# Grouping the 49 node blocks of a graph kernel's last stage from the back instead of from the front

## The chip, the cores and the metric

The kernel runs on one core of a Trainium2 chip. The metric is the device time of one execution in microseconds, as the median of several. Five engines work side by side: TensorE (PE, with its weight loads as PEld), VectorE (DVE), ScalarE (ACT), GpSimd (POOL) and SyncE (SP), which only issues transfers here.

## What is computed

A graph block on 6250 nodes of width 256: a graph convolution and a linear attention are added to `x`, and then a mixture of four experts whose router is a graph attention. Only the last part lies in the stage that is changed:

```python
e = leaky_relu(a_src[src] + a_dst[dst])          # per edge and head
ee = exp(e - segment_max(e, dst)[dst])
alpha = ee / (segment_sum(ee, dst)[dst] + 1e-16)
agg = segment_sum(h[src] * alpha, dst) + b_gat
scores = layernorm(agg, ln_gamma, ln_beta).reshape(M, HEADS, 4).mean(1)
w = softmax(top_k(scores, 2))                     # gate of the two chosen experts
for ei in range(4):
    hh = gelu(x @ W1[ei] + b1[ei])
    out = out + g[..., None] * (hh @ W2[ei] + b2[ei])
```

## The kernel before

The 6250 nodes lie in 49 blocks of 128, numbered 0 to 48 (the last has 106 rows). The stage before has sorted the edges by target node. The last stage (from line 1534) runs over these blocks and over 49 chunks of sorted edge slots, 2048 slots each, and takes roughly the last third of the time. Each engine has its own program, and semaphores join them.

POOL gathers the router rows of each chunk with 16 indirect transfers (line 1624), one for each 128 slots. SP stores a finished chunk to a table in memory (line 1595). In the middle of chunk c, before its ninth gather, POOL issues one further indirect transfer (line 1632) for node block c - 2: up to 40 consecutive rows of the table for each of its 128 nodes, into one of two buffers. After the last chunk it issues those of blocks 47 and 48, which wait for the last store of SP.

The blocks are worked on in groups of W = 2: group m was blocks 2m and 2m + 1, so there were 24 pairs and then block 48 alone as group 24. For each group DVE runs one chain of some 45 dependent instructions over all its blocks at once. It copies the own rows and builds a slot mask (lines 1738 to 1740); waits until the gathers of every block of the group have landed; makes the scores (1742 to 1747, after which ACT takes the exponential, 1699); multiplies (1751) and sums (1753) the rows; and works out the gates (to line 1794, with a root and an exponential on ACT, 1701 and 1703). Then, block by block, four instructions of line 1799 add the gated expert outputs to the result, and SP stores the block (line 1590, in block order, and in its program between the chunk stores).

PE computes the hidden layer of a group ahead of need (`hidden(m+1)` ahead of `outputs(m)`, lines 1655 and 1670). ACT applies the activation of group m + 2 (line 1691) after the last exponential of group m. The expert outputs of a block (line 1670, with the bias matmuls of line 1668) are written to one of two PSUM slots, b % 2, so PE may write block b only when line 1799 is through with block b - 2. POOL may refill a buffer of gathered rows only when DVE has summed the group two before.

Of the kernel before, what the change touches and what calls it, by code (L numbers as in the profile page):

```python
# [27 lines left out]
P = 128  # L28
# [61 lines left out]
def build(nc, x, src, dst, gnn_w, gnn_b, w_qkv, w_out, b_out, w_gat, att_src, att_dst, b_gat,  # L90
# [3 lines left out]
    NB = -(-N // P)  # L94
    NP = NB * P
    LAST = N - (NB - 1) * P
    KD = D // P
    INNER = w_out.shape[1]
    DH = 64
    HM = INNER // DH  # L100
    NE, _, FF = w1.shape
    FT = FF // P
    HT = NE * FT
# [46 lines left out]
    def sem(name):  # L150
        live.append(nc.alloc_semaphore(name=name))
        return live[-1]
# [14 lines left out]
    with top:  # L167
# [1108 lines left out]
        XT = sb(top, "x1n_cols", [P, KD, NP])  # L1276
# [257 lines left out]
        W = 2  # L1534
        PAIRS = (NB + W - 1) // W
        SL1 = RK + 1
        width = lambda m: min(W, NB - m * W)
        with ExitStack() as st:
            w1s = sb(st, "w1_sb", [P, KD, NE, FF])
            w2s = sb(st, "w2_sb", [P, HT, D])  # L1540
# [28 lines left out]
            n_used, h_ps, hid_ok, y_ps, done, o_out = sem("node_used"), sem("hidden_ps"), sem("hidden_ok"), sem("expert_ps"), sem("mixed"), sem("mixed_out")  # L1569
# [33 lines left out]
            @block.gpsimd  # L1603
            def _(pool):
                nc.gpsimd.iota(kio[:, :], pattern=[[1, SL1]], base=0, channel_multiplier=0, allow_small_or_imprecise_dtypes=True).then_inc(kio_ok, 1)
                nc.gpsimd.memset(tri[:, :, :, :], 1.0).then_inc(tri_z, 1)
                pool.wait_ge(tri_z, 1)

                nc.gpsimd.affine_select(out=tri[:, 0, :, :], in_=tri[:, 0, :, :], compare_op=ALU.is_gt, fill=0.0,
                                        base=0, pattern=[[-1, NE], [1, NE]], channel_multiplier=0).then_inc(tri_ok, 1)  # L1610
                nc.gpsimd.affine_select(out=tri[:, 1, :, :], in_=tri[:, 1, :, :], compare_op=ALU.is_gt, fill=0.0,
                                        base=0, pattern=[[1, NE], [-1, NE]], channel_multiplier=0).then_inc(tri_ok, 1)

                def gather_chunk(c):
                    q = c % 3
                    if c < 2:
                        pool.wait_ge(ix_in[c], 16)
                    if c >= 3:
                        pool.wait_ge(outs[q], 16 * (c // 3))
                    for j in range(CT):  # L1620

                        if j == CT // 2 and c >= 2:
                            gather_nodes(c - 2)
                        nc.gpsimd.indirect_dma_start(row_buf[:, q, j, :], None, TAB, bass.IndirectOffsetOnAxis(ap=ix[:, c, j:j + 1], axis=0)).then_inc(got[q], 16)  # L1624

                def gather_nodes(b):
                    m, i = b // W, b % W
                    need = min(b + 1, CHUNKS - 1)
                    pool.wait_ge(outs[need % 3], 16 * (need // 3 + 1))
                    if m >= 2 and i == 0:  # L1630
                        pool.wait_ge(n_used, m - 1)
                    nc.gpsimd.indirect_dma_start(nodes[:, m % 2, i, 0:RK * PAY], None, GD[0:(need + 1) * ROWS, :], bass.IndirectOffsetOnAxis(ap=rsi2[:, b:b + 1], axis=0)).then_inc(n_in[m % 2], 16)  # L1632

                for c in range(CHUNKS):
                    gather_chunk(c)
                for b in range(CHUNKS - 2, NB):
                    gather_nodes(b)

            @block.tensor
            def _(pe):  # L1640
                pe.wait_ge(w_in, 16 * (NE + 5))
                nc.tensor.transpose(py[:, 0, 0:HT], b1r[:, :], ident[0:HT, 0:HT]).then_inc(b1_ps, 1)
                pe.wait_ge(b1_ok, 1)
                pe.wait_ge(b2_ch, 9)
                pe.wait_ge(one_ok, 1)

                def hidden(m):
                    n = width(m) * P
                    for g in range(HT // 2):
                        G = m * (HT // 2) + g  # L1650
                        if G >= 4:
                            pe.wait_ge(hid_ok, 2 * (G - 3))
                        for t in (2 * g, 2 * g + 1):
                            for k in range(KD):
                                mm = nc.tensor.matmul(phid[:, g % 4, (t % 2) * W * P:(t % 2) * W * P + n], w1s[:, k, t // FT, (t % FT) * P:(t % FT + 1) * P],  # L1655
                                                      XT[:, k, m * W * P:m * W * P + n], start=k == 0, stop=k == KD - 1)
                        mm.then_inc(h_ps, 1)

                def outputs(m):
                    pe.wait_ge(hid_ok, HT * (m + 1))  # L1660
                    for i in range(width(m)):
                        b = m * W + i
                        if b >= 2:
                            pe.wait_ge(done, NE * (b - 1))
                        for e in range(NE):
                            y_ = py[:, b % 2, e * D:(e + 1) * D]
                            if e % 2 == 0:
                                nc.tensor.matmul(py[:, b % 2, e * D:(e + 2) * D], oneb[:, :], b2p[:, e * D:(e + 2) * D], start=True, stop=False, skip_group_check=True)
                            for t in range(FT):
                                mm = nc.tensor.matmul(y_, hid[:, m % 2, e * FT + t, i * P:(i + 1) * P], w2s[:, e * FT + t, :], start=False, stop=t == FT - 1, skip_group_check=True)  # L1670
                        mm.then_inc(y_ps, 1)

                hidden(0)
                for m in range(PAIRS):
                    if m + 1 < PAIRS:
                        hidden(m + 1)
                    outputs(m)

            @block.scalar
            def _(act):  # L1680
                act.wait_ge(b1_ps, 1)
                nc.scalar.copy(b1c[:, :], py[:, 0, 0:HT]).then_inc(b1_ok, 1)
                act.wait_ge(b1_ok, 1)

                def gelu(m):
                    n = width(m) * P
                    for t in range(HT):
                        act.wait_ge(h_ps, m * (HT // 2) + t // 2 + 1)
                        if m >= 2 and t == 0:
                            act.wait_ge(y_ps, W * (m - 1))  # L1690
                        nc.scalar.activation(hid[:, m % 2, t, 0:n], phid[:, t // 2 % 4, (t % 2) * W * P:(t % 2) * W * P + n], ACT.Gelu, bias=b1c[:, t:t + 1]).then_inc(hid_ok, 1)  # L1691

                gelu(0)
                gelu(1)
                for m in range(PAIRS):
                    w = width(m)
                    rows = nodes[:, m % 2, 0:w, :].rearrange("p b (k c) -> p b k c", c=PAY)
                    act.wait_ge(a_z, m + 1)
                    nc.scalar.activation(rows[:, :, :, GW:PAY], sc[:, 0:w, :, :], ACT.Exp).then_inc(a_e, 1)  # L1699
                    act.wait_ge(q_at, m + 1)  # L1700
                    nc.scalar.activation(v[:, 3, 0:w], v[:, 2, 0:w], ACT.Sqrt).then_inc(q_ok, 1)  # L1701
                    act.wait_ge(g_at, m + 1)
                    nc.scalar.activation(es[:, 1, 0:w, :], es[:, 0, 0:w, :], ACT.Exp).then_inc(g_ok, 1)
                    if m + 2 < PAIRS:
                        gelu(m + 2)

            @block.vector
            def _(dve):
# [18 lines left out]
                link = chain(dve, ch, 0, None)  # L1727
                for m in range(PAIRS):
                    w, q = width(m), m % 2
                    blk = slice(m * W, m * W + w)  # L1730
                    rows = nodes[:, q, 0:w, :].rearrange("p b (k c) -> p b k c", c=PAY)
                    s_ = sc[:, 0:w, :, :]
                    wide = lambda t, n: t.unsqueeze(len(t.shape)).to_broadcast([*t.shape, n])
# [59 lines left out]
                    link(nc.vector.reciprocal(v_(2), v_(1)))  # L1793
                    link(TT(g_, g_, wide(v_(2), NE), ALU.mult))
                    for i in range(w):
                        b = m * W + i
                        dve.wait_ge(y_ps, b + 1)
                        for e in range(NE):
                            nc.vector.scalar_tensor_tensor(out=X[:, b, :], in0=py[:, b % 2, e * D:(e + 1) * D], scalar=gate[:, b, e:e + 1], in1=X[:, b, :],  # L1799
                                                           op0=ALU.mult, op1=ALU.add).then_inc(done, 1)  # L1800
                            dve.wait_ge(done, NE * b + e + 1)
# [27 lines left out]
```

## Time and profile before

| | us |
|---|---|
| median of 3 runs | 3139.54 |
| lowest, highest | 3134.06, 3142.44 |
| the profiled execution: time of the run | 3134.58 |
| the profiled execution: span of the trace | 3132.5 |

In the profiled execution the span is the time from the first to the last instruction, so 2.08 us of the run lie outside it. Over the whole span PE is busy for 72%, POOL for 67%, DVE for 62% and ACT for 30%. These are averages over stages of very different kinds, so the rows below are of the last stage alone, and above all of its last 60 us. Starts of instructions are in us from the start of the span.

### The profile page before, as it was taken

The page shows a single profiled execution, that of the slowest core. Times are in us where ns is not written, and L with a number is a line of the kernel's source. Part 1 is how long each engine was busy: PE and PEld are TensorE (multiplying, and loading weights), DVE is VectorE, ACT ScalarE, POOL GpSimd, SP SyncE. Part 2 cuts the span into 40 slices and gives each one's busy share as a digit, 9 for nine tenths or more (in the row PEclk, how much of TensorE's full clock was granted, in tenths as well). Part 3 has the DMA queues.
Part 4 walks back from the last instruction along what each step waited for, and adds up shares of the span by engine and source line. Part 5 has one row for each costly group of instructions (what it writes and reads, how often), then busy time and mean ns, then how long its engine had stood idle before and what let it go on. Part 6 is the DMA issues. An engine that isn't in the chain of part 4 may idle for free. (4 is left out here: it accounts for less than half of the span.)

```text
span 3132.5 us, 52136 instructions
## 1 busy us (share of the span) xinstructions
PE 2265.6 (72%) x16304; PEld 1720.5 (55%) x16304; DVE 1953.2 (62%) x4256; ACT 927.4 (30%) x1591; POOL 2085.0 (67%) x2078
## 2 busy tenths in 40 slices
PE   2878853888888888888884977077766677666764
PEld 1444442556655565556563867066655566555653
DVE  7787787988888888888863347023344433443345
ACT  1433302333333333333320122032233222322232
POOL 0124361777777777777776777677777777777773
PEclk7999955899999999999996995588888888888887
DMA  6512321111111111111115220311222222222221
GB/s 200 177 34 77 54 40 17 39 39 28 41 37 37 31 37 39 36 37 31 41 26 132 81 54 3 62 31 35 44 39 40 39 40 40 42 41 39 40 39 44
DMA packets 192729, 155.22 MB, mean 50 GB/s; under 512 B 95283, under 2 KB 166964, under 8 KB 192455
## 3 DMA queue, kind: packets, MB, share of 16 engines
q1 hardware_dynamic: 116135, 102.10, 12.9%
q0 software_dynamic: 67264, 43.20, 8.1%
q10 hardware_dynamic: 9216, 8.58, 0.9%
q8 instruction: 50, 0.82, 0.1%
q14 instruction: 64, 0.52, 0.1%
HBM read 121.73 MB, written 40.04 MB: 52 GB/s over the span
## 5 line engine op out<-in xcount | busy, mean ns | idle before, releaser
L1013 POOL DMA_INDIRECT router_src_sorted<-edge_src,edge_place x768 | 859.2, 1119 | 268.0 <-issue 247.3
L1624 POOL DMA_INDIRECT gather_rows<-router_table,gather_index x784 | 768.2, 980 | 240.0 <-issue 238.8
L1222 PE MATMUL ps_sums<-x_parts,counts 128*128 128x512 f16 x2450 | 632.0, 398 | 1.7 <-DVE sums L1125 1.7
L1655 PE MATMUL ps_hidden<-x1n_cols,w_sb 128*128 128x256 f32 (+1 forms) x1600 | 399.3, 414 | 306.5 <-ACT hidden L1691 300.4
L1655 PEld LDWEIGHTS ps_hidden<-x1n_cols,w_sb 128*128 128x128 f32 x1600 | 333.9, 214 | 368.1 <-ACT hidden L1691 309.4
L1173 ACT CAST counts<-ps_counts 128x800 f16<-128x800 f32 x400 | 329.6, 825 | 506.5 <-PE ps_counts L1210 504.4
L1222 PEld LDWEIGHTS ps_sums<-x_parts,counts 128*128 128x128 f16 x2450 | 313.9, 142 | 153.2 <-issue 31.7
L1742 DVE TENSOR_TENSOR slot_scores<-node_rows,slot_mask 128x328 f32<-128x328 f32 (+1 forms) x25 | 12.6, 503 | 586.8 <-DMA node_rows<-router_rows_sorted,router_starts 586.8
L1670 PE MATMUL ps_expert_out<-w_sb,hidden 128*128 128x256 f32 x1568 | 357.1, 381 | 0.0
L1210 PE MATMUL ps_counts<-high_onehot,low_onehot 128*128 128x100 bf16 x3200 | 225.4, 217 | 180.8 <-DVE high_onehot L62 177.7
L1670 PEld LDWEIGHTS ps_expert_out<-w_sb,hidden 128*128 128x128 f32 x1568 | 299.5, 191 | 50.9
L1013 POOL DMA_INDIRECT router_src_sorted<-attention x256 | 255.6, 998 | 99.0 <-issue 83.1
L1210 PEld LDWEIGHTS ps_counts<-high_onehot,low_onehot 128*128 128x128 bf16 x3200 | 182.9, 103 | 225.8 <-issue 170.1
L62 DVE TENSOR_TENSOR low_onehot<-src_low,low_ids 128x2048 bf16<-128x2048 bf16 x200 | 249.5, 1248 | 12.7 <-issue 2.5
L62 DVE TENSOR_TENSOR high_onehot<-src_high,low_ids 64x800 bf16<-64x800 bf16 x400 | 226.5, 566 | 6.3
L1691 ACT ACTIVATE hidden<-ps_hidden,b_cols 128x256 f32<-128x256 f32 (+1 forms) x400 | 158.6, 475 | 117.8 <-PE ps_hidden L1655 117.5
L639 PE MATMUL ps_kv<-wkv_cols,work 128*128 128x512 f32 x392 | 185.8, 619 | 0.0
L1699 ACT ACTIVATE node_rows<-slot_scores 128x328 f32<-128x328 f32 (+1 forms) x25 | 11.8, 471 | 487.3 <-DVE slot_scores L1747 487.3
L1189 ACT ACTIVATE places<-ps_places 128x441 f16<-128x441 f32 x128 | 69.2, 541 | 209.3 <-PE ps_places L1236 209.3
L362 POOL COPY x_parts<-x_parts_stage 128x512 f16<-128x512 f16 x49 | 30.2, 617 | 150.8 <-ACT x_parts_stage L579 150.8
L1236 PE MATMUL ps_places<-dst_high_onehot_s,dst_low_onehot_s 128*128 128x392 f16 (+7 forms) x1024 | 126.4, 266 | 0.0
L1236 PEld LDWEIGHTS ps_places<-dst_high_onehot_s,dst_low_onehot_s 128*128 128x128 f16 x1024 | 97.1, 100 | 51.5 <-issue 2.8
(302 smaller groups left out, 3647.8 us busy)
## 6 DMA issues: line engine op xcount, KB each, us to landing
dst_low_spread<-router_dst_low SPq DMA_DIRECT2D x128, 256.0 KB
gather_rows<-router_table,gather_index POOLq DMA_INDIRECT x784, 2.4
router_src_sorted<-edge_src,edge_place POOLq DMA_INDIRECT x768
router_rows_sorted<-gather_rows SPq DMA_DIRECT2D x49, 160.0 KB, 1.7
neighbour_sum<-sums SPq DMA_DIRECT2D x50, 128.0 KB, 2.8
xn_table<-x_rows SPq DMA_DIRECT2D x7, 896.0 KB
x_rows<-x_padded ACTq DMA_DIRECT2D x7, 896.0 KB, 13.5
neigh_rows<-neighbour_sum SPq DMA_DIRECT2D x49, 128.0 KB
```

The lines of the kernel that those rows point to most:

```text
L62: return nc.vector.tensor_tensor(out.rearrange("p n (w t) -> p n w t", t=2), ids.unsqueeze(2).to_broadcast([p, n, w // 2, 2]), iota.rearra ...
L639: mm = nc.tensor.matmul(pkv[:, q, half * INNER:(half + 1) * INNER], xc_[:, q, k * P:(k + 1) * P], wkv[:, k, half * INNER:(half + 1) * INNE ...
L1013: nc.gpsimd.indirect_dma_start(SL, bass.IndirectOffsetOnAxis(ap=at_, axis=0), what, None, bounds_check=CHUNKS * ROWS - 1, oob_is_err=False ...
L1173: nc.scalar.copy(at[:, q, g * G:(g + 1) * G, :].rearrange("p (k a) b -> p k (a b)", k=2), pb[:, g % 2, :, 0:G * HB]).then_inc(s["cnt_ok"], 1)
L1189: nc.scalar.activation(cp[:, q, :], pc[:, 0:(J + 1) * NB], ACT.Copy, scale=PLACE).then_inc(r["cp"], 1)
L1210: mm = nc.tensor.matmul(pb[:, g % 2, i // (G // 2), w:w + 2 * HB], ohl[:, u, c, :], ohh[:, u, c, :], start=True, stop=True)
L1222: mm = nc.tensor.matmul(pm[:, j, :], at[:, q, :, j * HB + k], xhl[:, k, :], start=k == 0, stop=k == NB - 1)
L1236: mm = nc.tensor.matmul(pc[:, (j + 1) * NB:(J + 1) * NB].rearrange("p (a b) -> p a b", b=NB), dlo[:, q, j, :], dhi[:, q, j:j + 1, 0:NB].to ...
L1624: nc.gpsimd.indirect_dma_start(row_buf[:, q, j, :], None, TAB, bass.IndirectOffsetOnAxis(ap=ix[:, c, j:j + 1], axis=0)).then_inc(got[q], 16)
L1655: mm = nc.tensor.matmul(phid[:, g % 4, (t % 2) * W * P:(t % 2) * W * P + n], w1s[:, k, t // FT, (t % FT) * P:(t % FT + 1) * P], XT[:, k, m ...
L1670: mm = nc.tensor.matmul(y_, hid[:, m % 2, e * FT + t, i * P:(i + 1) * P], w2s[:, e * FT + t, :], start=False, stop=t == FT - 1, skip_group ...
L1691: nc.scalar.activation(hid[:, m % 2, t, 0:n], phid[:, t // 2 % 4, (t % 2) * W * P:(t % 2) * W * P + n], ACT.Gelu, bias=b1c[:, t:t + 1]).th ...
```

## The change

The odd block goes from the back to the front. Group 0 is block 0 alone; group m from 1 to 24 is blocks 2m - 1 and 2m; the last group is the pair 47 and 48. There are still 25 groups. The order in which POOL gathers, SP stores and DVE adds the blocks is the same; what moves is which blocks share one chain on DVE, one hidden layer on PE and one activation on ACT.

```diff
-        width = lambda m: min(W, NB - m * W)
+        SHORT = PAIRS * W - NB
+        first = lambda m: max(0, m * W - SHORT)
+        width = lambda m: first(m + 1) - first(m)
...
-                    m, i = b // W, b % W
+                    m = (b + SHORT) // W
+                    i = b - first(m)
...
-                                                      XT[:, k, m * W * P:m * W * P + n], start=k == 0, stop=k == KD - 1)
+                                                      XT[:, k, first(m) * P:first(m) * P + n], start=k == 0, stop=k == KD - 1)
...
-                        b = m * W + i
+                        b = first(m) + i
...
-                            act.wait_ge(y_ps, W * (m - 1))
+                            act.wait_ge(y_ps, first(m - 1))
...
-                    blk = slice(m * W, m * W + w)
+                    blk = slice(first(m), first(m) + w)
...
-                        b = m * W + i
+                        b = first(m) + i
```

## Rows read from the trace of the kernel before

**Rows 1.** Chain that ended last: start us, us, engine, instruction; its end.

```profile
3086.64 3.20 issue
3090.07 4.26 DMA node_rows<-router_rows_sorted,router_starts
...
3117.40 1.78 DVE node_sums L1753
```

**Rows 2.** Busy time by stretch, about one pair of blocks in mid-stage.

```profile
core 0: us, PE busy (x) PEld busy (x) DVE busy (x) ACT busy (x) POOL busy (x), PEclk, DMA share, GB/s
2500.00:2544.00 44.00, 31.14 (x132) 26.24 (x132) 18.01 (x50) 12.41 (x23) 33.63 (x35) 0.85 0.22 41
```

**Rows 3.** Waits of DVE from 2100 us on: waiter, releaser, us in total, times, longest.

```profile
DVE slot_scores L1742 <- DMA node_rows<-router_rows_sorted,router_starts: 536.3, 23, 24.7
```

**Rows 4.** Timeline, early in the stage: POOL's node gathers, and one pair's start on DVE.

```profile
2070.91 0.95 POOL L1632 DMA_INDIRECT node_rows<-router_rows_sorted,router_starts  x1 [0.31 <-issue]
...
2092.17 0.95 POOL L1632 DMA_INDIRECT node_rows<-router_rows_sorted,router_starts  x1 [0.30 <-issue]
...
2096.08 0.50 DVE L1742 TENSOR_TENSOR slot_scores<-node_rows,slot_mask 128x328 f32<-128x328 f32 x1 [50.48 <-DMA node_rows<-router_rows_sorted,router_starts]
...
2099.55 1.52 DVE L1751 TENSOR_TENSOR node_rows<-node_rows 128x1312 f32<-128x1312 f32 x1 [0.54 <-ACT node_rows L1699]
2099.68 2.21 POOL L1624 DMA_INDIRECT gather_rows<-router_table,gather_index  x1 [0.31 <-issue]
```

**Rows 5.** Timeline, last pair that runs beside POOL's gathers: blocks 44 and 45.

```profile
3054.23 0.95 POOL L1632 DMA_INDIRECT node_rows<-router_rows_sorted,router_starts  x1 [0.31 <-issue]
...
3058.29 0.50 DVE L1742 TENSOR_TENSOR slot_scores<-node_rows,slot_mask 128x328 f32<-128x328 f32 x1 [22.59 <-DMA node_rows<-router_rows_sorted,router_starts]
...
3075.68 0.95 POOL L1632 DMA_INDIRECT node_rows<-router_rows_sorted,router_starts  x1 [0.31 <-issue]
...
3077.57 0.32 DVE L1738 COPY node_rows<-router_rows 128x40 f32<-128x40 f32 x1
...
3078.20 0.22 DVE L1740 TENSOR_SCALAR slot_mask<-slot_mask 128x82 f32<-128x82 f32 x1
```

**Rows 6.** Timeline, last POOL gathers and the last pair, blocks 46 and 47.

```profile
3091.32 0.94 POOL L1632 DMA_INDIRECT node_rows<-router_rows_sorted,router_starts  x1 [0.30 <-issue]
3094.42 0.50 DVE L1742 TENSOR_TENSOR slot_scores<-node_rows,slot_mask 128x328 f32<-128x328 f32 x1 [16.00 <-DMA node_rows<-router_rows_sorted,router_starts]
...
3109.40 4.12 DVE L1799 SCALAR_TENSOR_TENSOR x_rows<-ps_expert_out,gates,x_rows 128x256 f32<-128x256 f32 x8
```

**Rows 7.** Timeline, DVE on block 48 alone, to its last instruction.

```profile
3113.55 0.18 DVE L1738 COPY node_rows<-router_rows 128x20 f32<-128x20 f32 x1
...
3116.53 0.84 DVE L1751 TENSOR_TENSOR node_rows<-node_rows 128x656 f32<-128x656 f32 x1 [0.41 <-ACT node_rows L1699]
...
3125.45 2.04 DVE L1799 SCALAR_TENSOR_TENSOR x_rows<-ps_expert_out,gates,x_rows 128x256 f32<-128x256 f32 x4
```

**Rows 8.** All node gathers (line 1632): time from issue to landing, min/median/max.

```profile
DMA to landing us min/median/max: 3.5/3.8/5.1
```

**Rows 9.** Timeline, PE's expert outputs of block 48, after its last idle time.

```profile
3111.59 0.59 PE L1668 MATMUL ps_expert_out<-b_rows,ones_rows 65*128 65x512 bf16 x1 [18.31 <-DVE x_rows L1799]
3111.97 6.26 PE L1670 MATMUL ps_expert_out<-w_sb,hidden 128*128 128x256 f32 x16
3118.28 3.62 PE L1670 MATMUL ps_expert_out<-w_sb,hidden 128*128 128x256 f32 x16
```

**Rows 10.** Busy time by stretch, as in rows 2: last gathers, then PE's clock as block 48's matmuls run.

```profile
3090.00:3093.00 3.00, 3.00 (x16) 2.53 (x14) 0.00 (x0) 0.00 (x0) 1.89 (x2) 1.00 0.85 235
...
3111.50:3115.00 3.50, 3.41 (x9) 2.69 (x10) 3.19 (x10) 0.00 (x0) 0.00 (x0) 0.50 0.24 80
3115.00:3118.00 3.00, 3.00 (x10) 2.40 (x9) 2.49 (x5) 1.62 (x2) 0.00 (x0) 0.62 0.00 0
3118.00:3122.00 4.00, 3.90 (x19) 3.04 (x16) 3.32 (x14) 0.51 (x2) 0.00 (x0) 1.00 0.00 0
```

## The prediction, written before the changed kernel was run

> **What bounds the kernel now.** I read the chain that ended last first, from its end backwards. The reader is to see two regimes. In the last 40 us [rows 1] the chain is a store of SP (an issue gap of 3.20 us), one gather that lands after 4.26 us, and then DVE to the end. Ahead of that it is POOL alone, gather after gather. Next I read the busy time by stretch: in 44 us, about one pair, POOL is busy for 33.63 us, the rest being gaps of 0.3 us between its instructions, DVE for 18.01, PE for 31.14, ACT for 12.41 [rows 2]. The waits of DVE confirm it: 23 waits for node gathers, 536.3 us in all [rows 3]. So in mid-stage POOL sets the pace and DVE has more than 23 us to spare in each pair. After POOL's last gather the roles turn, and each us of DVE counts. The last two timelines show that DVE does 46 and 47 as one pair from 3094.42 [rows 6] and block 48 alone from 3113.55 to 3127.49 [rows 7]. 5.01 us more pass to the end of the span, 3132.5: the last store.
>
> **The front of the stage.** Block 0 now makes a group of its own. Its gather is issued at 2070.91, block 1's at 2092.17 [rows 4]; DVE waited 50.48 us for the first pair, so a single block's chain fits ahead of the second group and costs DVE nothing on the path. What could cost is POOL's pace. Two node gathers without a pair's work between them are 21.26 us apart [rows 4]. From block 0's gather to block 46's, at 3075.68 [rows 5], there are 46 such steps, 977.96 us, but 1004.77 passed: 26.81 us too many, 1.17 for each of the 23 pairs that DVE worked on in that time. One source is in sight: a gather that starts 0.13 us into the multiply of line 1751 takes 2.21 us and not 0.95 [rows 4]. After the change 22 pairs and one single block stand ahead of block 46's gather. 22 by 1.17 is 25.64. The single block's multiply takes 0.84 us where a pair's takes 1.52 [rows 4, 7], so I take 0.7 for it, with 0 and 1.17 as ends. The sum is 26.3, 0.5 less than before. How a multiply meets a gather varies by as much, so I take 0 for this term, with -1.2 and +1.0 as ends.
>
> The Trainium skill (SBUF — State Buffer, "Who interferes with whom") has a DVE instruction with two SBUF inputs contend with a GpSimd instruction that reads SBUF, and lets the order of issue decide who blocks. The stretched gather agrees: 2099.55 + 1.52 + 0.95 = 2102.02, and it ended at 2101.89. If by that rule every gather came first, DVE would wait instead and POOL would win back most of the 26.3 us; that is the third rival below.
>
> **The tail.** The new group 23 is 45 and 46. It no longer waits for block 47, whose gather needs the last chunk stored. Step by step:
> 1. Block 46's gather is issued at 3075.68 [rows 5].
> 2. To DVE's line 1742: 3.91 us early in the stage, 4.06 late [rows 4, 5]; I take 4.0, with 3.8 and 5.0 from the median and maximum of all landings as ends [rows 8]. DVE starts at 3079.7. It is free: the pair before ends a whole pair's pitch earlier.
> 3. A pair from line 1742 to the next group's line 1738: 3058.29 to 3077.57, 19.28 us beside POOL [rows 5]; 3094.42 to 3113.55, 19.13, alone [rows 6, 7]. I take 19.2: 3098.9.
> 4. The next group's lines 1738 to 1740 end 0.85 us after they begin [rows 5]: 3099.75.
> 5. Group 24, 47 and 48, is a pair: 19.1 us, 3118.85. Before, DVE ended at 3127.49.
> 6. The last store: 5.01 us as before. Block 47's store now leaves only about 2.1 us ahead of it and could share its engines. In a dense stretch the chip moved 235 GB/s [rows 10], so its 131 kB are worth 0.56 us: I take 0, with 0.6 as the upper end.
>
> The span ends at 3123.86, a gain of 8.64 us. Read otherwise: DVE's last stretch of work starts 14.7 us earlier, at 3079.7 instead of 3094.42, but is 6.1 us longer, as two pairs (39.15) follow one another where a pair and a single block did (33.07). With the ends of steps 1, 2 and 6 the gain is 6.0 to 10.1.
>
> **What must hide.** POOL's gather of 48 has to land before 3099.75, as the last group waits for it now; before, a pair went ahead without it. It was issued at 3091.32 [rows 6]; one more multiply, that of 45 and 46, at about 3083, now meets POOL ahead of it, so 1.2 us later, 3092.5. With block 47's 4.26 us [rows 1] it lands at 3096.8: 3 us of cover. On PE, the outputs of 47 wait for DVE to finish 45, at 3098.9 - 2.06 = 3096.85, those of 48 for 46. PE has then been idle for some 20 us, much as it is now before block 48 (18.31). There the first half took 6.29 us with its bias matmul, 3111.56 to 3117.85, the second 3.62 after a gap of 0.05 [rows 9], and the clock was granted at 0.50, then 0.62, then 1.00 [rows 10], that is 1.2 GHz first and 2.4 GHz in the end. Four halves at 6.29 + 3 by 3.67 are 17.3: 47 is ready at 3106.8 and wanted at 3114.75, 48 is ready at 3114.2 and wanted at 3116.8. Hidden, by 2.6 us. The hidden layer and activations of 47 and 48 come after group 22's exponential, one block step (21 us) earlier than block 48's did, so they are no limit. The SP queue holds the same stores in the same order; before block 45's it waits longer, but the last chunk's store stands ahead of it.
>
> **Rivals.**
> - *TensorE stays at 1.2 GHz for both last blocks.* Four halves at 6.29 end at 3122.0; block 48's additions (2.04) and the store bring 3129.1, a gain of 3.4 us: 3136.1. For it speaks the idle time, against it that the clock was at 1.00 within 6.5 us of the restart [rows 10]. Chance 0.08. The Trainium skill (TensorE: Matmul & The Clock Gate, "Seeing it yourself") reports the clock stuck low far longer than here; no run here shows it.
> - *The last gather lands late.* The pair 47 and 48 waits for two transfers that leave 1.25 us apart, when 0.85 of the DMA engines' time is taken [rows 10]. Each us of landing above 7.2 us costs one: at 15.9 us the kernel is level with before, at 25.3 us 0.3% slower, 3149 for the median. For it: this wait is new, and no row shows when block 48's rows came. Against it: the longest of 49 landings took 5.1 us [rows 8]. Chance 0.03, a slower kernel.
> - *DVE does not meet POOL as before.* If the multiplies fall into POOL's gaps, the pace of the stage gains up to the 26 us; half of that gives 3118 for the median. Against it: the distance from gather to multiply stays. Chance 0.04.
> - *The groups do not move as told,* some index keeping the old grouping: no change, 3139.5, chance 0.02; in the diff every use of m * W has become `first(m)`.
> - *The chain above,* 3130.9, chance 0.83.
>
> **How the numbers follow.** The profiled run took 3134.58 us, 2.08 outside its span; less 8.64 it is 3125.9. The median of the three runs is 5 us above the profiled one, 3139.54; I carry the gain over: 3130.9. Its range of 6.0 to 10.1 gives 3129.4 to 3133.5; the three runs spread over 8.4 us, so either median can lie off by some 4 us: 3125.5 to 3137.5. That holds the clock case too, and leaves out the other three. A measurement can tell about 0.3%, 9.4 us, from no change. The forecast gain lies 0.8 us under it; with the terms' ends and the spread I give 0.39 of the forecast's chance to the far side: 0.32, and with the third rival 0.36 for faster. The rest of the forecast, 0.51, the clock case and the unchanged grouping make 0.61; late landing 0.03.
>
> **What would show it.** After: line 1742 of the last-but-one group starts near 3079.7, while POOL still gathers; line 1738 of the last group follows without a wait, and so does line 1742. Line 1799 ends near 3118.9. PE is idle for 20 us ahead of block 47's outputs and 48's are ready before line 1799 asks. A wait of line 1742 for a gather, or of 1799 for PE, in the last pair would show steps 4 or 5 wrong; block 46's gather off 3075.7 by more than 1.2 us, step 1.

## The result and the profile after

| | before | after |
|---|---|---|
| median of 10 runs each, us | 3136.36 | 3126.93 |
| lowest, highest | 3128.38, 3143.53 | 3121.96, 3135.37 |
| profiled execution, span | 3132.5 | 3120.0 |

The ratio is 0.9962 with a 95% interval of 0.9948 to 0.9976: the kernel became faster by 0.38%, between 7.5 and 16.3 us. (The two medians alone differ by 9.4 us, a ratio of 0.9970, inside this interval.) The predicted time, 3130.9, is 4 us above the median and the range holds it; 3.2 of these 4 us come from the kernel before, whose median was 3139.54 over three runs and is 3136.36 over ten. But the forecast put its largest chance on a difference that a measurement cannot tell from none, and this one can.

The lines that answer to [rows 1] and [rows 4 to 9] follow; the change moved line 1738 to 1742, 1742 to 1746, 1751 to 1755, 1799 to 1803, 1632 to 1636, 1624 to 1627. First the end of the chain that ended last in the changed kernel (start us, us, engine, instruction):

```profile
3060.57 0.95 POOL gather_rows L1627
3071.80 3.87 DMA node_rows<-router_rows_sorted,router_starts
3079.17 1.53 DVE node_rows L1755
3080.73 3.37 DVE node_sums L1757
3099.32 1.53 DVE node_rows L1755
3100.88 3.40 DVE node_sums L1757
```

The store of SP and the wait for it (the gap of 3.20 us and the gather at 3090.07 in [rows 1]) are gone from the chain. It now turns from POOL to DVE at block 46's gather, 3071.80, and goes through two pairs on DVE (lines 1755 and 1757 appear twice). The timeline of the changed kernel, at the front of the stage and in its tail:

```profile
2070.29 0.95 POOL L1636 DMA_INDIRECT node_rows<-router_rows_sorted,router_starts  x1 [0.30 <-issue]
...
2076.38 0.84 DVE L1755 TENSOR_TENSOR node_rows<-node_rows 128x656 f32<-128x656 f32 x1 [0.41 <-ACT node_rows L1703]
2076.53 1.50 POOL L1627 DMA_INDIRECT gather_rows<-router_table,gather_index  x1 [0.30 <-issue]
...
2092.08 0.95 POOL L1636 DMA_INDIRECT node_rows<-router_rows_sorted,router_starts  x1 [0.30 <-issue]
...
3071.80 0.94 POOL L1636 DMA_INDIRECT node_rows<-router_rows_sorted,router_starts  x1 [0.30 <-issue]
3075.76 0.50 DVE L1746 TENSOR_TENSOR slot_scores<-node_rows,slot_mask 128x328 f32<-128x328 f32 x1 [23.70 <-DMA node_rows<-router_rows_sorted,router_starts]
...
3088.63 0.95 POOL L1636 DMA_INDIRECT node_rows<-router_rows_sorted,router_starts  x1 [0.30 <-issue]
3091.02 4.12 DVE L1803 SCALAR_TENSOR_TENSOR x_rows<-ps_expert_out,gates,x_rows 128x256 f32<-128x256 f32 x8
3093.21 0.58 PE L1672 MATMUL ps_expert_out<-b_rows,ones_rows 65*128 65x512 bf16 x1 [21.68 <-DVE x_rows L1803]
3093.59 5.10 PE L1674 MATMUL ps_expert_out<-w_sb,hidden 128*128 128x256 f32 x16
3095.18 0.18 DVE L1742 COPY node_rows<-router_rows 128x40 f32<-128x40 f32 x1
3095.91 0.50 DVE L1746 TENSOR_TENSOR slot_scores<-node_rows,slot_mask 128x328 f32<-128x328 f32 x1
3098.75 3.62 PE L1674 MATMUL ps_expert_out<-w_sb,hidden 128*128 128x256 f32 x16
...
3106.10 3.62 PE L1674 MATMUL ps_expert_out<-w_sb,hidden 128*128 128x256 f32 x16
3110.92 4.12 DVE L1803 SCALAR_TENSOR_TENSOR x_rows<-ps_expert_out,gates,x_rows 128x256 f32<-128x256 f32 x8
```

The last pair's line 1746, at 3095.91, carries no wait: DVE goes from one pair straight into the next. PE's busy time and granted clock (the last three numbers are PEclk, DMA share and GB/s) while it makes the last two blocks' outputs:

```profile
3093.00:3098.00 5.00, 4.79 (x15) 3.92 (x16) 4.62 (x12) 0.00 (x0) 0.00 (x0) 0.64 0.15 52
3098.00:3110.00 12.00, 11.71 (x55) 9.67 (x53) 10.29 (x30) 3.45 (x5) 0.00 (x0) 1.00 0.00 1
```

In the two profiled executions the 12.5 us divide into three: block 0's gather comes 0.6 us earlier (2070.91, now 2070.29), the stretch from it to block 46's gather is 3.3 us shorter (1004.77, now 1001.51), and from block 46's gather to the end it is 8.6 us shorter (56.82, now 48.20). The last part is the prediction's sum, 8.64. The middle one was put at 0, with 1.2 us as the most it could gain. So the question for the experiments is whether the front belongs to the change.

### The profile page after: what moved, and what is told of

Read it like the earlier page. It is cut to its first block and busy times, and to the rows that moved or that the text cites. A ratio compares the mean times of both kernels' runs of the same rounds, so it can differ in the third digit from the quotient of the medians.

```text
span 3120.0 us, 52135 instructions
## 1 busy us (share of the span) xinstructions
PE 2265.0 (73%) x16304; PEld 1720.4 (55%) x16304; DVE 1955.5 (63%) x4256; ACT 926.5 (30%) x1591; POOL 2080.7 (67%) x2078
## 5 line engine op out<-in xcount | busy, mean ns | idle before, releaser
L1746 DVE TENSOR_TENSOR slot_scores<-node_rows,slot_mask 128x328 f32<-128x328 f32 (+1 forms) x25 | 12.5, 500 | 576.0 <-DMA node_rows<-router_rows_sorted,router_starts 575.9
```

## The experiments

Theory: the gain is the tail's alone, as DVE starts the last two groups behind block 46's gather; the front differs between executions of any kernel. Rivals: the single block at the front makes POOL faster; the end is set by the last gather, or by PE, and not by DVE's two chains.

**The two kernels again.** Neither is edited.

> The kernel before, unchanged. Theory (the whole gain lies behind block 46's gather, the rest of the difference between the two profiles is scatter between executions): from block 46's gather to the end of the span 56.8 us as before, within 0.7; from block 0's gather to block 46's anything from 1000 to 1006 us, since it differs between executions of one kernel; ratio to before 1.000, within 0.002. Rival (the change also shortens the front of the stage by 3 us): 1004.8 us again from block 0's gather to block 46's, within 0.7.

> The changed kernel, unchanged. Theory (tail alone): from block 46's gather to the end 48.2 us, within 0.7, and a gain of 8.6 us, ratio 0.997; from block 0's gather to block 46's it lies no more than 1.2 us below the repeated kernel before, on average. Rival (the front gains too): 1001.5 us again, 3 us less than the kernel before on the same chip, and a gain of 12 us, ratio 0.996.

**The odd block elsewhere.**

```diff
-        SHORT = PAIRS * W - NB
-        first = lambda m: max(0, m * W - SHORT)
+        ALONE = 24
+        first = lambda m: m * W - int(m * W > ALONE)
...
-                    m = (b + SHORT) // W
+                    m = (b + int(b > ALONE)) // W
```

> The odd block in the middle: pairs up to 22 and 23, block 24 alone, then pairs to 47 and 48. The tail is that of the changed kernel. Theory (tail alone; 22 pairs and one single block meet POOL, wherever the single one stands): 48.2 us from block 46's gather to the end, the same time as the changed kernel from block 0's gather to block 46's, ratio 0.997. Rival (block 0 alone is what lets POOL run faster): the tail at 48.2, but block 46's gather 3 us later than in the changed kernel; ratio 0.998.

The same edit with `ALONE = 46`:

> The odd block between the last two pairs: 44 and 45, then 46 alone, then 47 and 48. Theory (the tail of the changed kernel is two whole pair chains on DVE behind block 46's gather): 46's chain takes 14.2 us from 4.0 us after its gather, so DVE is free 18.2 us after it; block 48's gather leaves 16.8 us after it and lands 4.1 us later, so now that gather sets the last pair's start, at 20.9, and with 24.1 us more the end is 45.0 us after block 46's gather: 11.8 us less than before, 3.2 less than the changed kernel; ratio 0.9962. Rival (the tail is set by the last gather already, not by DVE): 48.2 us as in the changed kernel, ratio 0.997. Rival (TensorE's lower clock delays block 48's outputs): a wait of the last pair's line 1803 for PE.

All times below come from the timelines in the same way. A step is the time between two node gathers with no pair's work between them; the excess is what the 46 steps from block 0's gather to block 46's took beyond that; the tail runs from block 46's gather to the end of the span. The ratio is to the kernel before on the same chip.

| kernel | step | block 0 to 46 | excess | tail | ratio, 95% interval |
|---|---|---|---|---|---|
| before | 21.26 | 1004.77 | 26.8 | 56.82 | |
| before again | 21.27 | 1002.08 | 23.7 | 56.68 | 1.0000, 0.9987 to 1.0013 |
| after | 21.22 | 1001.51 | 25.4 | 48.20 | 0.9962, 0.9948 to 0.9976 |
| after again | 21.22 | 1000.71 | 24.6 | 47.81 | 0.9974, 0.9961 to 0.9987 |
| block 24 alone | 21.27 | 1003.49 | 25.1 | 47.97 | 0.9967, 0.9955 to 0.9980 |
| block 46 alone | 21.27 | 1001.76 | 23.3 | 44.82 | 0.9950, 0.9933 to 0.9967 |

The tail is 56.8 and 56.7 us with the old grouping, 48.2, 47.8 and 48.0 with the last two pairs behind block 46's gather, wherever the single block stands. So the tail goes with the grouping behind block 46's gather. With block 46 alone it is 44.8, where 45.0 was expected. These rows of that kernel's timeline show why:

```profile
3084.08 0.95 POOL L1636 DMA_INDIRECT node_rows<-router_rows_sorted,router_starts  x1 [0.30 <-issue]
...
3088.15 0.33 DVE L1746 TENSOR_TENSOR slot_scores<-node_rows,slot_mask 128x164 f32<-128x164 f32 x1 [2.60 <-DMA node_rows<-router_rows_sorted,router_starts]
...
3092.61 0.84 DVE L1755 TENSOR_TENSOR node_rows<-node_rows 128x656 f32<-128x656 f32 x1 [2.56 <-ACT node_rows L1703]
...
3100.15 0.95 POOL L1636 DMA_INDIRECT node_rows<-router_rows_sorted,router_starts  x1 [0.31 <-issue]
...
3101.58 2.04 DVE L1803 SCALAR_TENSOR_TENSOR x_rows<-ps_expert_out,gates,x_rows 128x256 f32<-128x256 f32 x4
3103.66 0.18 DVE L1742 COPY node_rows<-router_rows 128x40 f32<-128x40 f32 x1
...
3104.77 0.50 DVE L1746 TENSOR_TENSOR slot_scores<-node_rows,slot_mask 128x328 f32<-128x328 f32 x1 [0.40 <-DMA node_rows<-router_rows_sorted,router_starts]
...
3119.78 4.12 DVE L1803 SCALAR_TENSOR_TENSOR x_rows<-ps_expert_out,gates,x_rows 128x256 f32<-128x256 f32 x8
```

Block 46's chain takes 15.5 us (3088.15 to 3103.66) where a pair's takes 19.4. It was expected to take 14.2, but its multiply waited 2.56 us for ACT instead of 0.41 as in [rows 7]: ACT was at the last group's activations until 3090.93. Counted from block 46's gather, DVE is free 3.8 us earlier than in the changed kernel and the end comes 3.4 us earlier; the other 0.40 us is the wait for block 48's gather. So in the changed kernel it is DVE's two chains that set the end, not the last gather. DVE never waits for PE in this tail, so the second rival falls too. The last gather left 16.1 us after block 46's (16.8 expected) and took 4.62 us to reach DVE (3100.15 to 3104.77; 4.1 expected), so the 45.0 came near partly by luck. By whole runs this kernel is not clearly told from the changed one: the intervals overlap.

**What sets the front.** The step is 21.22 us in both profiles of the changed kernel and 21.26 to 21.27 in the others. It is not the grouping's work: the pace differs by 2.6 ns for each gather (1.2484 against 1.2510 us from one to the next) from the stage's first one on, 50 us ahead of the first group. I supposed that the position of the built program matters and put one idle instruction on ScalarE.

```diff
+                act.nop(nofuse=True)
                 act.wait_ge(b1_ps, 1)
```

> The changed kernel with one idle instruction more on ScalarE, ahead of its first wait in the last stage. Each undisturbed gather of the stage came 1.248 us after the one before in both profiles of the changed kernel and 1.251 us in the four of the other kernels, from the first gather on. Theory 1 (the position of the built program matters, and the changed kernel has one instruction less in all): 1.251 here, 21.27 us for a step, and 2.2 us more in the stage. Theory 2 (the grouping itself makes it): 1.248 and 21.22. Both: 48 us from block 46's gather to the end.

> The changed kernel with one idle instruction more on ScalarE again, now timed. Its gathers follow one another at 1.251 us as in the kernel before. Theory (the change itself gains 8.7 us, all behind block 46's gather; the 2 us of faster gathers belong to the built program): ratio to before 0.9972, some 2 us less gain than the changed kernel. Rival (the gain has a further part in the stages before): ratio 0.9965 or less with the same tail of 48 us.

The same edit in the kernel before, and with block 46 alone:

> The kernel before with the same idle instruction more on ScalarE. Theory (the pace of the gathers goes with the built program): the pace is one of the two, 1.248 or 1.251 us, whichever; at 1.251 the ratio to before is 1.000, at 1.248 it is 0.9993 with a stage 2.2 us shorter. Rival (1.248 goes with the new grouping alone): 1.251. Both: 56.8 us from block 46's gather to the end.

> Block 46 alone between the last two pairs, with the idle instruction. Theory: 44.8 us from block 46's gather to the end as without it, 12 us less than before and 3.2 less than the changed kernel: ratio 0.9962 at a pace of 1.251 us for a gather, 0.9955 at 1.248.

| kernel | step | block 0 to 46 | excess | tail | ratio, 95% interval |
|---|---|---|---|---|---|
| after, idle instruction, first | 21.26 | 1002.99 | 25.0 | 47.91 | |
| after, idle instruction, timed | 21.22 | 1002.34 | 26.2 | 48.27 | 0.9966, 0.9953 to 0.9979 |
| before, idle instruction | 21.22 | 1000.25 | 24.1 | 56.60 | 1.0002, 0.9991 to 1.0013 |
| block 46 alone, idle instruction | 21.22 | 1001.21 | 25.1 | 45.12 | 0.9962, 0.9948 to 0.9976 |

The first execution bore the supposition out, and the second refuted it: the very same program had the step of 21.26 in one execution and 21.22 in another. These are two of its steps, first the one execution, then the other, in the timelines:

```profile
2395.34 0.94 POOL L1636 DMA_INDIRECT node_rows<-router_rows_sorted,router_starts  x1 [0.30 <-issue]
2416.60 0.95 POOL L1636 DMA_INDIRECT node_rows<-router_rows_sorted,router_starts  x1 [0.30 <-issue]
```

```profile
2404.79 0.94 POOL L1636 DMA_INDIRECT node_rows<-router_rows_sorted,router_starts  x1 [0.30 <-issue]
2426.01 0.94 POOL L1636 DMA_INDIRECT node_rows<-router_rows_sorted,router_starts  x1 [0.30 <-issue]
```

The two executions ran on different chips. But the chip alone does not choose the pace either: the first four kernels of the experiments ran on one chip and show both steps, and the kernel before with the idle instruction has 21.22 with the old grouping. So POOL's pace has two values that go neither with the grouping nor with the program alone; what chooses one stays open. The difference is worth 0.04 us by 46, 2 us. For the timed idle instruction the expected ratio, 0.9972, supposed the slower pace; 0.9966 decides nothing between its theory and its rival. Over all profiles the time from block 0's gather to block 46's is 1002.4 us on average with the old grouping (three) and 1001.9 with the new one (four): the front gains nothing that these show, as the old grouping's three lie 4.5 us apart.

**What POOL loses to DVE.** The multiply was taken out, and then every block made a group of its own. Each of these two kernels was executed once, so the traces are read and not the times.

```diff
-                    link(TT(hv, hv, wide(flat[:, :, GW:PAY], NE), ALU.mult))
```

> The changed kernel without the instruction of line 1755 (the rows are summed without their attention weights). Theory (POOL's lost time in mid-stage comes from this multiply): from block 0's gather to block 46's no more than 2 us above 46 steps of 21.2 us, so some 976 to 978 us where the changed kernel took 1001; no gather of the stage's pairs takes more than 1.3 us; the tail from block 46's gather is two multiplies shorter, 45.0 us. Rival (the loss comes from the other instructions of DVE that read two inputs, or from transfers): more than half of the 25 us stays.

```diff
-        PAIRS = (NB + W - 1) // W
+        PAIRS = NB
...
+        first = lambda m: m
...
+                    m = b
```

> 49 groups of one block. It prices a single block's chain and its cost to POOL. Theory (a chain is mostly fixed cost; POOL loses 0.7 us to a single block's multiply and 1.17 to a pair's): each step from one node gather to the next takes 21.2 + 0.7 us, so 1008 us from block 0's gather to block 46's; behind it 46's chain frees DVE at 18.2 us, 47's begins at 19.7 when its rows land, 48's follows it directly, each 14.2 us, and the end is 52.5 us after block 46's gather: 4 us more than in the changed kernel, 4 less than before. Rival (a chain's time goes with the blocks in it, so that grouping does not matter): two single blocks in DVE take no longer than a pair's 19.9, and the end is 44 us after.

Without the multiply the 46 steps took 982.85 us and the excess fell from 25 to 4.9: the multiply makes four fifths of it, and less than expected (976 to 978 us, no more than 2 of excess). No gather took more than 1.3 us, as expected. The tail was 44.94 us (45.0 expected). The rest sits at other instructions of the chain, as on these gathers of that kernel, which end 0.82 us behind lines 1748 and 1751:

```profile
2115.39 0.94 POOL L1627 DMA_INDIRECT gather_rows<-router_table,gather_index  x1 [0.30 <-issue]
2116.49 0.50 DVE L1748 SCALAR_TENSOR_TENSOR slot_scores<-slot_scores 128x328 f32<-128x328 f32 x1
2116.64 1.17 POOL L1627 DMA_INDIRECT gather_rows<-router_table,gather_index  x1 [0.30 <-issue]
...
2117.79 0.50 DVE L1751 TENSOR_TENSOR slot_scores<-slot_scores,node_max 128x328 f32<-128x328 f32 x1
2118.12 0.99 POOL L1627 DMA_INDIRECT gather_rows<-router_table,gather_index  x1 [0.30 <-issue]
```

With 49 single groups the excess was 16.5 us, 0.36 for a block, where 0.7 was expected, so the 46 steps took 993.1 us and not 1008. The tail was 53.0 (52.5 expected). In it block 47's chain took 16.0 us instead of 14.2, since DVE's line 1754 waited 2.45 us for ACT, which was busy with the next block's activation:

```profile
3084.47 0.84 DVE L1754 TENSOR_TENSOR node_rows<-node_rows 128x656 f32<-128x656 f32 x1 [2.45 <-ACT node_rows L1702]
```

The rival, a chain's time in proportion to its blocks, falls: two single blocks after one another take 29 us, a pair 20. The one execution took 3116.06 us beside 3139.68 for the kernel before on the same chip.

The timelines also show why a short multiply costs POOL so little. In the twelve profiles with the multiply, all 298 gathers that it stretched by more than 0.1 us ended 0.81 to 0.83 us behind its end. In [rows 4] the multiply ends at 2101.07 and the gather at 2101.89. So a gather loses what is left of the multiply when it comes. A pair's multiply (1.52 us) lasts longer than the 1.25 us from one gather to the next; all 23 beside POOL's gathers in the changed kernel met one, and POOL lost 0.94 us on average. A single block's (0.84 us) cost a gather time in 30 of 47 cases with single groups, and POOL lost 0.34 us on average over the 47.

**A version from both findings.** Single blocks cost POOL less, and a pair at the very end costs DVE less than two single ones.

```diff
-        PAIRS = (NB + W - 1) // W
+        PAIRS = NB - 1
...
+        first = lambda m: m if m < PAIRS else NB
...
+                    m = min(b, PAIRS - 1)
```

> Blocks 0 to 46 each alone, then 47 and 48 as a pair: 48 groups. Theory (POOL loses 0.36 us to a single block's chain, as in the kernel of 49 single groups, so 16 us instead of 25 over the stage; the last pair starts when block 48's rows land, as with block 46 alone): from block 0's gather to block 46's 993 to 995 us, from there to the end 45 us: 9 + 12 us less than before, ratio 0.993. Rival (the mid-stage gain of the single groups was scatter of one execution): 1001 us or more and ratio 0.996.

The ratio is 0.9919, 0.9905 to 0.9934, the median 3113.76 us beside 3137.87 for the kernel before: faster than the kernel before and than the changed kernel, and the expected 0.993 lies in the interval. From block 0's gather to block 46's it took 993.85 us, the tail 45.55. Against the old grouping these two stretches gain 8.5 and 11.2 us, 19.7 together, a little less than the 20.7 us at which the ratio's interval begins; where the rest lies stays open. The last pair waits 3.66 us for block 48's rows, so the gather bounds the end there:

```profile
3084.20 0.95 POOL L1635 DMA_INDIRECT node_rows<-router_rows_sorted,router_starts  x1 [0.30 <-issue]
...
3089.51 0.50 DVE L1745 TENSOR_TENSOR slot_scores<-node_rows,slot_mask 128x328 f32<-128x328 f32 x1 [3.66 <-DMA node_rows<-router_rows_sorted,router_starts]
3104.51 4.12 DVE L1802 SCALAR_TENSOR_TENSOR x_rows<-ps_expert_out,gates,x_rows 128x256 f32<-128x256 f32 x8
```

## Why the prediction was right or wrong

**Where it failed: the step from the gain to the chances.** "A measurement can tell about 0.3%, 9.4 us, from no change" stood without a working. As the forecast gain of 8.64 us lies 0.8 us under that line, 0.61 went to no change. The runs showed a finer limit: with ten runs of each kernel the interval reaches 0.14%, some 4.4 us, to either side, and its near end was 0.24%. The measured gains were 0.38%, then 0.26% again, 0.33% with block 24 alone and 0.34% with the idle instruction, four timings of the same tail: 0.33% on average, 10 us. All four intervals hold the forecast 0.9972, and none holds 1. The sum itself is not shown to be too small: the average lies 1.6 us above it, well within these intervals.

With enough runs the scatter of single executions (15 us between the kernel before's ten) does not hide a shift of 9 us. In the profiles it lies mostly ahead of the stage: block 0's gather came at 2070.91 and 2080.64 in the two of the kernel before, while the tails differ by 0.1 us.

**Step 1, the front.** Taken as 0, with -1.2 and +1.0 as ends; the profiled pair showed -3.3, outside, and block 46's gather came 3.9 us before 3075.7, which the prediction had named as the sign that step 1 is wrong. 1.9 us of the 3.3 are POOL's pace (46 by 0.04), of which no row of the one trace before could tell, and 1.4 the excess (26.8, now 25.4). Over the repeated profiles nothing speaks against 0. The 0.7 us for a single block's multiply was too much: 0.57 in the changed kernel (21.79 us from block 0's gather to block 1's against 21.22), 0.00, 0.59 and 0.47 in its three other profiles, and 0.36 on average over the 46 of the all-single kernel. The first of these fits the Trainium skill's lock (SBUF — State Buffer, "Who interferes with whom"): 2076.38 + 0.84 + 0.95 is 2078.17, and the stretched gather ended at 2078.03. In the repeated profile of the changed kernel, where nothing was lost, the gather came first:

```profile
2084.51 0.94 POOL L1627 DMA_INDIRECT gather_rows<-router_table,gather_index  x1 [0.30 <-issue]
2084.58 0.84 DVE L1755 TENSOR_TENSOR node_rows<-node_rows 128x656 f32<-128x656 f32 x1 [0.41 <-ACT node_rows L1703]
```

Neither took longer than alone. Nor did a multiply in any of the twelve profiles take more than 0.08 us over its usual 0.84 or 1.52 us: when the gather comes first, DVE hardly waits.

**Steps 2 to 6, the tail.** Measured in the profiled run, with the prediction in brackets: from the gather to line 1746 3.96 us (4.0); the first pair 19.42 (19.2); lines 1742 to 1744 with the step to 1746 0.73 (0.85); from the last pair's line 1746 to the end 24.09 (24.1). Together 48.20 (48.2): two terms missed by 0.2 and 0.1 us in opposite directions, so the agreement is a little lucky, but the path is the forecast one. No term for the last store was needed: it took 4.96 us behind 1803, as before.

**What had to hide.** The last gather leaves at 3088.63; with the 4.62 us measured with block 46 alone it is there at 3093.25, 2.7 us early (3 forecast). In the last kernel above it took 5.31 us. Block 48's outputs end at 3109.72 and are wanted at 3112.98: 3.3 us of cover (2.6 forecast), and DVE never waits for PE in this tail. The forecast's 6.29 us for PE's first half was misread: in [rows 9] it runs from 3111.59 to 3118.23, 6.64 us, which leaves 2.3 us of cover. PE restarted after 21.68 us without work at 1.2 GHz. Its granted clock was 0.50 until 3096, 0.64 on average over the first 5 us, and 1.00 from 3098 on, so its first 16 matmuls took 5.10 us, where they took 6.26 before block 48. Neither the clock rival nor the late gather came about. "DVE does not meet POOL as before" did not either with pairs, but the kernels with single groups show that there were some 8 us in it.

## What to carry to other kernels

Where a producer sets the pace and a consumer's chain has a large fixed part, look at the last items. Put the last ones into one chain, and let the consumer be free when their input comes. Taking the odd, narrow group away from the very end shortened the tail by 8.6 us, at the front or in the middle alike; just ahead of the last pair it shortened it by 12 us, as the narrow chain then takes a whole one's place in the tail. Count the tail from the transfer that last releases the consumer, since that distance repeated within 0.5 us while whole runs scattered by 15; and before calling a gain too small to tell, ask how many runs the comparison will have.

## What the runs showed that I had not expected

- POOL's indirect gathers came 1.2484 or 1.2510 us apart for a whole stage, one or the other, also in two executions of the same program; over 46 steps that is 2 us.
- Splitting a pair's multiply into two half-size ones costs POOL less in all: 16.5 and 17.5 us of excess with single blocks against 23 to 27 with pairs. A gather loses what is left of the multiply when it comes, and a short one is often over by then.
- A single block's gates cost DVE 14 us, a pair's 20, and yet 47 single groups and one pair made the fastest of the timed kernels, since DVE has the time in mid-stage and POOL has not.
